# A maximum pass that leads the exponentials by 24 slots instead of 32

### What is the reference?

```python
def _L0_attn_ref(x, Wq, bq, Wk, bk, Wv, bv, Wo, bo):
    q = (x @ Wq.T + bq).reshape(b, s, NHEADS, DK)     # k, v alike
    w = jnp.einsum('bshd,bzhd->bhsz', q, k) / jnp.sqrt(jnp.float32(DV))
    w = jax.nn.softmax(w, axis=-1)
    vw = jnp.einsum('bhsz,bzhd->bshd', w, v).reshape(b, s, NHEADS * DV)
    return vw @ Wo.T + bo
...
    for c in range(NUM_NOD):                          # the cell; nodes[-1] is its input
        q = ew[c, 0] * (nodes[in_q] @ We[eq] + be[eq])   # k, v alike
        o = _mha(q, k, v, Wq[c], Wk[c], Wv[c], Wo[c])    # softmax attention
        nodes[c] = act_w[c] * o + q
    return _layernorm(nodes[NUM_NOD - 1], ln_g, ln_b)
...
x = x + _L0_attn_ref(_layernorm(x), ...)
x = x + _L0_ffn_ref(_layernorm(x), ...)
```

### What was edited?

The maximum pass of a step begins at slot 8 of the iteration before and ends at slot 7 of the step's own iteration. The rows of maxima are transposed in slots 25 (first group of heads) and 9 (second group) instead of 20 and 1, into a score bank instead of a region of the ring. The reciprocal of the denominators stands in slot 6 instead of 8. On GpSimd the second group's split comes between the split of k and the context; on the queue of SyncE the store of k's parts, the reloads of denominators and the loads of the next iteration are placed around the later rows.

```diff
-AT_MROW1, AT_K, AT_Q1, AT_Q, AT_V, AT_OUT, AT_T1, AT_MROW0, AT_T2 = 1, 2, 4, 6, 11, 15, 17, 20, 28
-AT_DEN, AT_RDEN = 2, 8
+AT_MROW1, AT_K, AT_Q1, AT_Q, AT_V, AT_OUT, AT_T1, AT_MROW0, AT_T2 = 9, 2, 4, 6, 11, 15, 17, 25, 28
+AT_DEN, AT_RDEN = 2, 6
+LEAD = 24
...
+def maximum_at(g, n):
+    return divmod(SLOTS * g + n + LEAD, SLOTS)
+def has_max_at(g, n):
+    return 0 <= maximum_at(g, n)[0] < STEPS
...
+def maximum_rows(g, n):
+    return [("mrow", 1)] * (n == AT_MROW1 and has_b(g)) + [("mrow", 0)] * (n == AT_MROW0 and has_max(g))
...
 # sc_uses
-        uses += scores[:2] + projections(g, n) + scores[2:]
+        uses += maximum_rows(g, n) + scores[:2] + projections(g, n) + scores[2:]
...
 # SyncE: mrow_move
-                evacuated(sp, g, pair, ("mrow", hg))
+                sc_emptied(sp, g, pair, ("mrow", hg))
...
 # TensorE
+            def maximum_row(g, pair, use):
+                kind, hg = use
+                done = value("mrow", g, pair, 1 if hg else 1 + has_b(g))
+                pe.wait_ge(s["m_split"], done)
+                bank = sc_claim(pe, g, pair, use)
+                for k in range(NB):
+                    last = pe.matmul(bank[32 * (k // 2):32 * (k // 2) + 3 * GROUP, 128 * (k % 2):128 * (k % 2) + 128],
+                                     msp[:, hg, k].rearrange("p a h -> p (a h)"), identb[:, :], start=True, stop=True)
+                last.then_inc(s["scores_ready"], 1)
...
-                hg, qb = u // 32, u % 32 // 4
-                rows, h = rows_and_slot(g + 1, hg, max_head(g + 1, u), False)
+                step, at = maximum_at(g, u // 2)
+                hg, qb = at // 16, at % 16 // 2
+                rows, h = rows_and_slot(step, hg, max_head(step, u), False)
...
 # ScalarE
+            def maximum_row(g, pair, use):
+                bank = sc_filled(act, g, pair, use)
+                act.activation(mrow_sb[0:96 + 3 * GROUP, use[1], :], bank[0:96 + 3 * GROUP, 0:S // 4], ACT.Copy).then_inc(s["exp_done"], 1)
...
 # GpSimd
             def m_split(g, pair, hg, nth):
-                if hg:
-                    evacuated_before(pool, g, pair)
-                else:
-                    evacuated(pool, g, pair, ("max", 31))
+                evacuated(pool, g, pair, ("max", 2 * ((16 * hg + 15 - LEAD) % SLOTS) + 1))
...
+            def between(g, pair):
+                if has_b(g):
+                    m_split(g, pair, 1, 0)
+                if has_out(g):
+                    context(g, pair)
```

More of the change, by code:

```diff
@@ L67, in rows_and_slot, with score_head @@
     return slice(0, KM if high else KR), GROUP * hg + j
-def score_head(step, at):
-    return (0, 2, 1, 3)[at] if paired(step) and paired(step + 1) else at
+def maximum_at(g, n):
+    return divmod(SLOTS * g + n + LEAD, SLOTS)
+def has_max_at(g, n):
+    return 0 <= maximum_at(g, n)[0] < STEPS
+def score_head(g, n, at):
+    return (0, 2, 1, 3)[at] if paired(g) and paired(maximum_at(g, n)[0]) else at
 def max_head(step, u):
@@ L111, in ring_uses @@
     for n in range(SLOTS):
-        tiles = [[("max", 2 * n)], [("max", 2 * n + 1)]] if has_max(g) else [[], []]
-        uses += first_chores(g, n) + tiles[0] + mid_chores(g, n) + tiles[1]
-    return uses
[L117 to L124, removed]
+        tiles = [[("max", 2 * n)], [("max", 2 * n + 1)]] if has_max_at(g, n) else [[], []]
+        uses += tiles[0] + chores(g, n) + tiles[1]
+    return uses
+def maximum_rows(g, n):
+    return [("mrow", 1)] * (n == AT_MROW1 and has_b(g)) + [("mrow", 0)] * (n == AT_MROW0 and has_max(g))
 def projections(g, n):
@@ L144, in chores @@
     out = []
-    if n == AT_MROW1 and has_b(g):
-        out.append(("mrow", 1))
     if n == AT_OUT and has_out(g):
@@ L150, in chores @@
         out.append(("t1", 0))
-    if n == AT_MROW0 and has_max(g):
-        out.append(("mrow", 0))
     if n == AT_T2 and tail(g) == "mid":
@@ L426, in evacuated @@
                 eng.sem_inc(s["sp_tick"], 1)
[L428 to L434, removed]
         def split(eng, tick, src, parts, tmp, step, first, done):
@@ L634, in mrow_loads, with loads_after @@
                 return mrow_total(g if hg else g + 1, pair)
+            def loads_after(g, pair):
+                if has_proj(g):
+                    sc_emptied(sp, g, pair, ("q", 1))
+                if has_q1(g):
+                    hold(sp, s["q1_stored"], value("q1", g, pair, 16, 16))
+                if has_max(g):
+                    sc_emptied(sp, g, pair, ("v", 1))
+                if has_out(g):
+                    evacuated(sp, g, pair, ("out", 0))
+                if has_out(g) and tail(g) == "":
+                    hold(sp, s["node_stored"], node_value(g, pair))
+                loads_for(g + 1, pair)
             def body(g, pair):
@@ L647, in body @@
                     sp.dma_start(den[:, :], dens.rearrange("h (a t) -> (h a) t", a=16)).then_inc(s["den_loaded"], 16)
-                if has_b(g):
-                    mrow_move(g, pair, 1, par, value("mrow", g, pair, 1), mrow_loads(g, pair, 1))
+                if has_proj(g):
+                    st = g + 2 if pair is None else pair * 2 + (g + 2)
+                    if has_q1(g):
+                        sc_emptied(sp, g, pair, ("q1", 1))
+                        sp.dma_start(resid[st + STEPS], q1[:, :]).then_inc(s["q1_stored"], 16)
+                    hold(sp, s["k_split"], value("proj", g, pair, 1))
+                    sp.dma_start(parts_k[par].rearrange("a h d t -> (h d) a t"), ksp[:, :, :]).then_inc(s["parts_stored"], 16)
                 if has_out(g):
@@ L658, in body @@
                         sp.dma_start(rden_b[DH * h:DH * h + DH, h % 2, :], src.broadcast_to([DH, S])).then_inc(s["rden_loaded"], 16)
+                if has_b(g):
+                    mrow_move(g, pair, 1, par, value("mrow", g, pair, 1), mrow_loads(g, pair, 1))
                 if has_proj(g):
[L660 to L665, removed]
                     hold(sp, s["q_split"], value("proj", g, pair, 1))
@@ L679, in body @@
                         hold(sp, s["scores_ready"], sc_after(g, pair, ("s", 63)))
+                    elif g > G0:
+                        sp.wait_ge(s["ring_full"], value("ring", g, pair, ring_use(g, ("max", 2 * (SLOTS - LEAD)))[0] + 1))
                     aug_loads(g, 0)
-                if has_max(g):
-                    mrow_move(g, pair, 0, 1 - par, value("mrow", g, pair, 1 + has_b(g)), mrow_loads(g, pair, 0))
-                if tail(g):
+                if tail(g) == "mid":
                     b = (g - 1) // 2 if pair is None else pair + (g - 1) // 2
[L685 to L689, removed]
-                    else:
-                        hold(sp, s["final_step"], value("last", g, pair, 3, 3))
-                        sp.dma_start(out[(g - 1) % B].rearrange("(k p) d -> p k d", p=128), xhat[:, :, :]).then_inc(s["final_stored"], 16)
+                    evacuated(sp, g, pair, ("t1", 0))
+                    sp.dma_start(x1_tok[b], xtok[:, :, :]).then_inc(s["tok_stored"], 16)
                 if g == G0:
@@ L699, in body @@
                     negs_loads(0)
[L700 to L720, removed]
+                if g < STEPS and g != ATTN_STEPS:
+                    loads_after(g, pair)
+                if g == G0:
+                    second_part()
+                    negs_loads(1)
+                if has_max(g):
+                    mrow_move(g, pair, 0, 1 - par, value("mrow", g, pair, 1 + has_b(g)), mrow_loads(g, pair, 0))
+                if tail(g) == "mid":
+                    evacuated(sp, g, pair, ("t2", 0))
+                    sp.dma_start(xt[b + 4], rest2).then_inc(s["xt_stored"], 16)
+                    hold(sp, s["xt_stored"], value("mid", g, pair, 16, 16))
+                    hold(sp, s["tok_stored"], value("mid", g, pair, 16, 16))
+                if tail(g) == "last":
+                    hold(sp, s["final_step"], value("last", g, pair, 3, 3))
+                    sp.dma_start(out[(g - 1) % B].rearrange("(k p) d -> p k d", p=128), xhat[:, :, :]).then_inc(s["final_stored"], 16)
+                if g == ATTN_STEPS:
+                    loads_after(g, pair)
                 if has_proj(g) and g > G0:
@@ L723, in body @@
                         hold(sp, s["scores_ready"], sc_after(g, pair, ("s", 127)))
+                    else:
+                        sp.wait_ge(s["ring_full"], value("ring", g, pair, ring_use(g, ("max", 2 * (SLOTS + 16 - LEAD)))[0] + 1))
                     aug_loads(g, 1)
@@ L815, in chore @@
                 kind, hg = use
[L816 to L824, removed]
+                if kind == "out":
                     pe.wait_ge(s["loaded"], value("loads", g + 1, pair))
@@ L845, in score @@
                 hg, qh, kc = n // 16, n // 8 % 2, n % 8
-                rows, h = rows_and_slot(g, hg, score_head(g, j), True)
+                rows, h = rows_and_slot(g, hg, score_head(g, n, j), True)
                 for m in column_tiles(g):
@@ L852, in max_scores @@
             def max_scores(g, pair, u, half):
```

(49 more changed lines are left out.)

### What did one profiled run look like?

The page is one execution under the profiler, slowest core; times in us unless marked ns, Lnnn a source line. Parts: engine busy times, 40 slices in busy tenths (PEclk is TensorE's granted clock), DMA queues, the critical chain, the costliest instruction groups (busy, mean ns, idle before and its releaser), DMA issues.

```text
span 3224.3 us, 86493 instructions
## 1 busy us (share of the span) xinstructions
PE 3046.5 (94%) x37325; PEld 1190.5 (37%) x37325; DVE 2562.1 (79%) x2466; ACT 2384.1 (74%) x4610; POOL 813.9 (25%) x698
## 2 busy tenths in 40 slices
PE   4899999999999999999999999999999999999984
PEld 3122222223444444444444444444444444443431
DVE  7888888887877888877888877888887878887841
ACT  0078888887777777777777777777777777777783
POOL 1212232223233122222212222212222212223123
PEclk7589999999999999999999999999999999999997
DMA  6322222345343545343445453354444344534211
GB/s 177 101 62 63 71 90 69 92 90 116 94 83 93 103 90 112 93 95 85 91 90 112 98 107 78 81 103 99 107 97 83 93 95 89 112 93 82 58 31 35
DMA packets 166009, 291.11 MB, mean 90 GB/s; under 512 B 36727, under 2 KB 67083, under 8 KB 165478
## 3 DMA queue, kind: packets, MB, share of 16 engines
q1 hardware_dynamic: 165628, 285.59, 39.5%
HBM read 193.17 MB, written 92.31 MB: 89 GB/s over the span
## 4 chain that ended last, share of the span: by engine, by line
PE 81%; DVE 11%; ACT 4%; issue 2%; SPq 1%; DMA 1%; POOL 0%; ACTq 0%; POOLq 0%; DVEq 0%
PE acc L879 25%; PE sc L848 25%; PE ring L859 22%; DVE mx L1260 9%; PE sc L811 5%; ACT probs L967 3%; PE sc L808 2%; PE ring L829 2%; PE ring L839 0%; ACT ctx_t L999 0%; SPq L498 0%; DVE xhat L1237 0%; SPq L609 0%; DMA xt<-rest_t 0%; DVE stats L1216 0%
## 5 line engine op out<-in xcount | busy, mean ns | idle before, releaser
L1260 DVE TENSOR_REDUCE mx<-ring 128x1 f32<-128x1024 f32 x2048 | 2425.5, 1219 | 507.4 <-PE ring L859 499.8
L967 ACT ACTIVATE probs<-sc 128x512 f32<-128x512 f32 x4096 | 2155.6, 602 | 573.9 <-PE sc L848 569.1
L859 PE MATMUL ring<-k_aug,q_aug 96*32 96x512 bf16 (+1 forms) x13696 | 1560.1, 382 | 60.3 <-DVE mx L1260 46.5
L848 PE MATMUL sc<-q_aug,k_aug 99*32 99x512 bf16 (+1 forms) x13696 | 1527.4, 381 | 28.2 <-ACT probs L967 19.2
L879 PE MATMUL acc<-probs,v_sb 128*32 128x512 f32 x8192 | 1071.9, 595 | 3.8 <-ACT ctx_t L999 3.7
L848 PEld LDWEIGHTS sc<-q_aug,k_aug 99*32 99x32 bf16 (+1 forms) x13696 | 418.5, 95 | 899.3 <-ACT probs L967 539.7
L859 PEld LDWEIGHTS ring<-k_aug,q_aug 96*32 96x32 bf16 (+1 forms) x13696 | 411.3, 96 | 639.1 <-DVE mx L1260 344.6
L879 PEld LDWEIGHTS acc<-probs,v_sb 128*32 128x32 f32 x8192 | 236.4, 110 | 230.7 <-issue 72.8
L439 POOL CAST msp<-mx 128x32 bf16<-128x32 f32 x64 | 13.5, 211 | 1201.8 <-DVE mx L1260 1201.8
L1042 POOL TENSOR_TENSOR ctx_t<-ctx_t,rden_b 128x2048 f32<-128x2048 f32 x32 | 145.8, 4555 | 673.5 <-DMA rden_b<-rdens 673.5
L985 ACT ACTIVATE q<-sc,w_a 128x512 f32<-128x512 f32 x110 | 75.6, 687 | 45.4 <-PE sc L811 43.9
(11 more groups left out here) (114 smaller groups left out, 930.4 us busy)
## 6 DMA issues: line engine op xcount, KB each, us to landing
k_aug<-parts_k SPq DMA_DIRECT2D x300, 128.0 KB
q_aug<-parts_q SPq DMA_DIRECT2D x300, 128.0 KB
parts_k<-ksp SPq DMA_DIRECT2D x32, 768.0 KB, 4.5
parts_q<-qsp SPq DMA_DIRECT2D x32, 768.0 KB, 3.6
xv<-xt SPq DMA_DIRECT2D x32, 512.0 KB, 5.4
res_sb<-resid SPq DMA_DIRECT2D x32, 512.0 KB, 6.6
rden_b<-rdens SPq DMA_DIRECT2D x256, 64.0 KB, 2.3
xk<-xt SPq DMA_DIRECT2D x31, 512.0 KB, 3.7
```

Source lines behind the costliest of these rows:

```text
L848: last = pe.matmul(bank[m, :], k_aug[rows, g % 2, h, 128 * kc + m.start:128 * kc + m.stop], q_aug[rows, g % 2, h, 512 * qh:512 * qh + 512] ...
L859: last = pe.matmul(region[m, half, :], q_aug[rows, par, h, 128 * qb + m.start:128 * qb + m.stop], k_aug[rows, par, h, 512 * half:512 * hal ...
L967: act.activation(probs[:, n % PRING, score_head(g, j), :], bank, ACT.Exp).then_inc(s["exp_done"], 1)
L1260: dve.tensor_reduce(mx[:, u // 32, u % 32 // 4, h:h + 1], region, AX.XY, ALU.max).then_inc(free, 1)
```

### What were the times without the change?

| what | value |
|---|---|
| time, median of 3 runs (lowest to highest) | 3227.87 us (3226.01 to 3229.38) |
| profiled execution's own time; span | 3226.82 us; 3224.3 us |
| mean granted TensorE clock | 0.973 |
| TensorE matmuls busy | 3046.5 us (94%) |
| VectorE busy | 2562.1 us (79%) |
| of it maxima, 2048 tiles | 2425.5 us |
| ScalarE busy | 2384.1 us (74%) |
| of it exponentials, 4096 tiles | 2155.6 us |
| GpSimd busy | 813.9 us (25%) |
| chain that ended last | TensorE 81%, VectorE 11%, ScalarE 4% |

### Did it help?

Change in run time: -0.32%.

The changed kernel takes 3219.19 us (median of 11 runs, 3211.48 to 3225.92) against 3230.31 us (11 runs, 3225.21 to 3235.82): ratio 0.9968 with a 95% interval of 0.9959 to 0.9978, 11.1 us faster.

A forecast was written before the change was run, and what follows sets the result against it. The prediction took TensorE to bound the kernel's middle, VectorE the front and ScalarE the back. Front and back net -15.8 us, row moves -19 and late normalisation +9 summed to -26 us, about 3202 us, range 3184 to 3219.

The forecast's parts named there:

- front, eight slots fewer: At the kernel's start, 32 slots of maxima alone become eight fewer, at 2.35 us each: 18.8 us saved, all on the path.
- back, eight slots with maxima too: At the kernel's end, eight slots of scores alone become combined, 2.61 us each against 2.23: 3.0 us lost.
- moves of the rows of maxima: Moves through a score bank instead of the ring, where one costs 1.1 us: 0.3 us back in 63 moves, -19 us.
- GpSimd's late normalisation: In tail steps it starts two or three slots later, missing uses at slots 26 and 28: 1.5 us in six steps, +9 us.
- combined slots: Mid-kernel slots with a step's scores, the next step's maxima and value products; TensorE bounds them, VectorE repeating every 2.61 us.
- The rival: At both row moves TensorE waits for GpSimd, 0.5 us in each of 63, nothing comes back: 3253 us; slower was given 0.07.

### Why was the prediction right in direction and wrong in size?

The prediction was 26 us faster, about 3202 us with a range of 3184 to 3219; measured were 11.1 us faster, 3219.19 us, just outside the range.

The forecast's terms in us, and what the profiled executions show for each:

```
term                                                forecast   shown
front, eight slots fewer                             -18.8     -10.9
back, eight slots with maxima too                     +3.0      +2.8
moves of the rows of maxima                          -19       -29.5  (iterations 9 to 28, once instructions come in time)
GpSimd's late normalisation                           +9        +5.9  (iterations 29 and 30)
transfers reordered on SyncE's queue             not a term     +31.9 (iterations 9 to 28)
iterations 0 to 6                                not a term     -6.8
```

Errors of both signs partly cancel: had the moves given back only the 19 us of the forecast, hardly anything would have been left of the gain of 11.1 us. That the direction came out right is in part luck.

**The main cause, and the step that failed: TensorE's instructions came late.** The prediction read from the kernel before that TensorE sets the time of the combined slots, and took it that what is saved in a slot is saved in the end. The transfers that the change reorders on SyncE's queue it put at nothing, without a reason; they cost about 28 us (31.9 us between the two traces). The change issues the seven loads of the next iteration directly behind twelve loads of k and q, where the transfers of the rows of maxima used to lie between. The DMA engines are then full for 20 us around these loads, where it was 12, and a 16 KB block of TensorE's instructions starts up to 18.8 us behind the one before, 531 instructions later. TensorE then stands for up to 3.0 us; behind the longest gaps the granted clock falls to half (1.2 of 2.4 GHz) for 3.4 or 6.8 us. With the seven loads issued behind the transfers of the rows again the kernel took 3204.69 us; with the twelve loads split in two besides, 3190.83 us, with no such gap left in iterations 9 to 28, and TensorE busy 1599.90 us of a stretch of 1600 us there. So late instructions took back 3219.19 - 3190.83 = 28.4 us of a gain that would have been 39.5 us. The profile of the changed kernel gives nearly as much: nine gaps of 17.3 us in all, and three falls of the clock that cost 3.4 us of work each, 27.5 us. A further gap of 2.3 to 2.5 us, in iteration 7, was left in each of these three kernels and isn't in the 28.4 us.

The Trainium skill (Runtime: NRT & Kernel Launch, section "Instruction fetch mechanics") says that each sequencer fetches its instructions through its own DMA queue, in 16 KiB blocks of 256, while it works on the block before; the trace agrees (16,384 bytes, 255 instructions to a block). The same section of the Trainium skill gives TensorE a store of 2,048 instructions; here it ran dry 494 to 531 recorded instructions after the last fetch in time had begun, which is nearer to two blocks.

**The moves of the rows: right mechanism, too small.** The prediction took it that a move through the ring costs 1.1 us, and estimated that 0.3 us comes back from each of 63 moves, 19 us. A cell iteration without gaps takes 93.9 us after the change and 95.4 before, and with the rows put back into the ring, in the same slots (and the seven loads issued behind the rows' transfers in both), 95.2 us and the whole kernel 26.2 us more. In such an iteration a move through the score bank lengthens the exponentials' slots by 0.1 us, one through the ring by 0.7 us; the 1.1 us came from a late iteration with other work in it. With the rows in the ring TensorE waits 0.4 us for VectorE's maxima at each move, with the rows in a score bank not at all. In the iterations that hold two heads at a time nothing of this came back (86.0 and 86.1 us), and with the rows in the ring they took no longer (85.8 us).

**The front: over-sized.** The forecast was 8 slots of 2.35 us, 18.8 us; the first exponential came 10.9 us earlier. The slots themselves were saved, but the projections of k and q, which before had stood between maxima, now stand ahead of them, and the first maximum starts at 96.0 us where it started at 82.1. With the projections put back between maxima the first exponential is at 150.4 us, against 156.9 us on average in five kernels with them ahead, and the kernel takes 3213.75 us. This is a second step that failed: it counted the eight slots and didn't ask what else stood in the first eight.

**The back: right.** The forecast was 3.0 us for eight score slots that carry maxima too; that iteration became 2.8 us longer.

**GpSimd's late normalisation: right mechanism, other steps.** The forecast was 1.5 us in each of six steps, 9 us. In the four steps in the middle of the network no loss is seen (for instance 89.9 us against 90.5). In two of the last steps VectorE stands at slot 26, TensorE 3.96 us behind it, and the clock falls to half for 3.4 and 6.8 us after it; with VectorE's three final products put three slots later these two iterations took 193.7 us in place of 201.2, and 195.3 before the change.

**Left out of the sum:** iteration 6, the last whose scores hold two heads at a time, became 3.9 us shorter. By the diff its first eight slots now carry maxima of a paired step and not of the unpaired one after it; no run tests this by itself.

**The rival:** it had TensorE wait for GpSimd at the rows of maxima, 0.5 us in each move, and 3253 us. This did not happen: the weight loads of the rows do wait for GpSimd, 27.8 us in 63 waits (18.0 us in 32 before the change), but while TensorE's products go on; these show one such wait of 0.4 us, and a slot with a move is 0.1 us longer than one without.

**Open:** why the seven loads, issued directly behind the twelve in the kernel before, cost it only 8.4 us (3238.75 us), with 18 us of full engines. How late a block comes depends on where it falls due in the full stretch, and the profile doesn't show when it was asked for. In the changed kernel a 512 KB store also runs straight into the twelve loads, 0.4 us apart where it was 3.3 us; that was not tried by itself.

### What carries over to other kernels?

When a change moves transfers on a queue, look at how long all DMA engines are full in one stretch, even if none of these transfers is waited for: a dense engine's instructions come through the same engines, and a gap in the middle of one tile's products that the profile puts down to "issue", with nothing shown that ended it, is the sign. Keep bursts short enough for a block of instructions to pass; here two halves of six loads, and the next iteration's loads behind a later event, were worth 28 us. And give short moves a buffer that the limiting pair of engines doesn't hand back and forth: 0.65 us for each move here, with TensorE the engine that sets the time.

### What was not expected of the hardware?

- While 12 to 20 transfers kept the DMA engines full, the fetch of an instruction block began only when they were nearly over: with the twelve loads alone, the other seven issued later, the engines were full until about 1045 us, and a fetch began at 1045.4 us, 17.0 us behind the one before, where about 9 us are usual.
- A single gap in a TensorE that had been busy for hundreds of microseconds can halve its clock: in the changed kernel 2.52 us were followed by 3.4 us at half, 2.71 to 3.00 us by 6.8 us, while 1.50 us left it at 1.00. It isn't the gap's length alone: elsewhere 1.71 us drew a fall of 3.4 us, and 2.72 us drew none. A fall costs about as much as the gap: 6.8 us at half the clock are 3.4 us of work.
- The late blocks come in a pattern of seven iterations (9, 16 and 23 have the longest gaps): an iteration doesn't hold a whole number of blocks, but seven of them take 73 fetches in the trace. One iteration of such a trace says little of the next.
